# Sums of probabilities by products with ones, division after the weighing, and biases and small loads moved to other engines and queues

### Which function is being tuned?

```python
def attention(q, k, v):            # q = layernorm(x), k = v = context
    qh, kh, vh = split(q @ Wq + bq), split(k @ Wk + bk), split(v @ Wv + bv)
    logits = mask(einsum('bhqd,bhkd->bhqk', qh, kh) / 4)
    out = einsum('bhqk,bhkd->bhqd', softmax(logits), vh)
    return merge(out) @ Wo + bo

def lowprec_linear(x, w, b):
    return einsum('bsk,nk->bsn', block_quant(x, 3, 32), block_quant(w, 3, 32)) + b

x = x + tanh(g_xattn) * attention(layernorm(x), ctx, ctx)
h = gelu(lowprec_linear(layernorm(x), w_fc, b_fc))
x = x + tanh(g_ffn) * lowprec_linear(h, w_proj, b_proj)
```

### What does the change do?

- ScalarE's exponentials no longer sum. TensorE weighs a tile of ones and zeros with the same transposed probabilities that weigh the values, which gives each head's sum in the 16 rows where its attention lies. VectorE inverts these sums (2 x 154 a partition) and multiplies the attention by them, and ScalarE adds the value bias in a pass from SBUF to SBUF.
- bq is added by ScalarE as it spreads the queries (eight activations a batch where there were four), with a scaled bias made once.
- bo, times its gate, is added to the rows by an accumulating transfer from GpSimd's queue.
- The row loads of the feed-forward biases and their placing go from GpSimd's and SyncE's queues to ScalarE's; the load of bo goes to SyncE's, bq to ScalarE's, the gates to the front of ScalarE's.
- The written-out orders of all engines are new; at the start, for instance, the first hidden products stand ahead of the first batch's queries.

```diff
+            def load_bo():
+                sp.dma_start(bo_rows[:, :], bo[None, :].broadcast_to([P, D])).then_inc(bo_in, 16)
-            def place_biases():
-                sp.wait_ge(blank, IDLE + 1)
-                sp.wait_ge(bias_split, 12)
...
-            load_ctx(); load_w(0); load_square(wo_sb, Wo, wo_in); load_x(0); load_w(1); load_w(2); load_w(3)
-            load_x(1); load_other_ctx(); load_square(wk_sb, Wk, wk_in); place_biases(); load_x(6); turn_w(0)
...
+            load_ctx(); load_bo(); load_w(0); load_square(wo_sb, Wo, wo_in); load_x(0); load_w(1); load_x(1)
+            load_other_ctx(); load_w(2); load_w(3); load_square(wk_sb, Wk, wk_in); turn_w(0)
+            load_square(wq_sb, Wq, wq_in); turn_w(1); load_x(6); turn_x(0); turn_w(2); load_x(2); turn_w(3); load_x(7)
...
-            def load_rows():
-                pool.dma_start(fc_rest[:, 0, :], b_fc.rearrange("(q m) -> q m", m=64)).then_inc(bias_in, 16)
-                pool.dma_start(proj_rest[:, 0, :], b_proj.rearrange("(q m) -> q m", m=64)).then_inc(bias_in, 16)
-                pool.dma_start(bo_rows[:, :], bo[None, :].broadcast_to([P, D])).then_inc(bo_in, 16)
-                pool.dma_start(bq_row[:, :], bq[None, :]).then_inc(bq_in, 16)
+            def add_bo(b):
+                pool.wait_ge(gbo_done, 1)
+                pool.wait_ge(rowsn_done, b + 1)
+                pool.dma_start(xin[:, ROWS_TILE[b]:ROWS_TILE[b] + 2, :], gated_bo[:, None, :].broadcast_to([P, 2, D]),
+                               accum_op=ALU.add).then_inc(bo_added[b], 16)
...
                 for c in range(KC):
                     for k in range(KC):
-                        mm(q_ps[:, c, :], wq_sb[:, k, c * P:(c + 1) * P], rowsT[:, k, :], start=(k == 0), stop=False)
-                    last = mm(q_ps[:, c, :], bq_row[:, c * P:(c + 1) * P], ones_f[:, :], start=False, stop=True)
+                        last = mm(q_ps[:, c, :], wq_sb[:, k, c * P:(c + 1) * P], rowsT[:, k, :], start=(k == 0),
+                                  stop=(k == KC - 1))
...
-                pe.wait_ge(probs_done, RB * b + BLOCKS.index(rb) + 1)
+                pe.wait_ge(exp_done, RB * b + BLOCKS.index(rb) + 1)
...
+            def weigh_ones(b):
+                pe.wait_ge(pT_sb, NU * (b + 1))
+                for c in range(KC):
+                    for half in range(2):
+                        for j in range(4):
+                            mm(den_ps[32 * j:32 * j + 32, c, :], ones_v[:, half:half + 2, :],
+                               probsT0[:, 8 * c + 2 * j + half, 0:CTX], start=(half == 0), stop=False)
+                    for half in range(2):
+                        for j in range(4):
+                            last = mm(den_ps[32 * j:32 * j + 32, c, P:CTX], ones_v[0:R1, half:half + 2, :],
+                                      probsT1[:, 8 * c + 2 * j + half, 0:R1], start=False, stop=(half == 1))
+                last.then_inc(den_mm, 1)
...
-                    mm(wo_ps[:, t, :], ones_f[:, 0:P], bo_rows[0:1, :], start=True, stop=False)
                     for c in range(KC):
                         last = mm(wo_ps[:, t, :], attT[:, b, c, first:first + P], wo_sb[:, c, :],
-                                  start=False, stop=(c == KC - 1))
+                                  start=(c == 0), stop=(c == KC - 1))
...
+            def scale_bq():
+                act.wait_ge(masks_done, 1)
+                act.wait_ge(bkv_in, 48)
+                for c in range(KC):
+                    last = run(bq_mask[:, c, :], query_mask[:, :], ACT.Copy, scale=bq_sb[:, c:c + 1])
+                last.then_inc(bq_done, 1)
...
-                for j in range(4):
-                    last = run(qdiag[:, :, :, j, :], q_ps[:, :, :].rearrange("p c (n r) -> p c n r", r=32), ACT.Copy,
-                               scale=query_mask[:, j:j + 1])
+                for c in range(KC):
+                    for j in range(4):
+                        last = run(qdiag[:, c, :, j, :], q_ps[:, c, :].rearrange("p (n r) -> p n r", r=32), ACT.Identity,
+                                   bias=bq_mask[:, c, j:j + 1], scale=query_mask[:, j:j + 1])
...
                     last = run(probs[:, at:at + keys], in_ps[:, m // 2, m % 2 * keys:(m % 2 + 1) * keys],
-                               ACT.Exp, bias=neg_max[:, b, rb, m:m + 1], accum_out=den[:, b, rb, m:m + 1])
+                               ACT.Exp, bias=neg_max[:, b, rb, m:m + 1])
...
-                act.wait_ge(att_mm, b + 1)
-                for c in range(KC):
-                    last = run(attT[:, b, c, P:P + CTX], att_ps[:, c, :], ACT.Identity, bias=bv_sb[:, c:c + 1])
+                act.wait_ge(att_divided, b + 1)
+                for c in range(KC):
+                    last = run(attT[:, b, c, P:P + CTX], attT[:, b, c, P:P + CTX], ACT.Identity, bias=bv_sb[:, c:c + 1])
...
+                nc.vector.memset(ones_v[:, 0:3:2, :], 1.0).then_inc(blank, 1)
+                nc.vector.memset(ones_v[:, 1, :], 0.0).then_inc(blank, 1)
...
-            def invert_sums(b, i):
-                rb = BLOCKS[i]
-                dve.wait_ge(exp_done, RB * b + i + 1)
-                nc.vector.reciprocal(rden[:, b, rb, :], den[:, b, rb, :]).then_inc(rden_done, 1)
-
-            def scale_probs(b, i):
...
+            def invert_sums(b):
+                dve.wait_ge(den_mm, b + 1)
+                nc.vector.reciprocal(den_inv[:, :, :], den_ps).then_inc(den_inverted, 1)
+
+            def divide_att(b):
+                dve.wait_ge(att_mm, b + 1)
+                dve.wait_ge(den_inverted, b + 1)
+                tt(attT[:, b, :, P:P + CTX], att_ps, den_inv[:, :, :], ALU.mult).then_inc(att_divided, 1)
...
-                dve.wait_ge(rowsn_done, b + 1)
+                dve.wait_ge(bo_added[b], 16)
```

More of the change, by code:

```diff
@@ L77, in build @@
     IDLE = 1
+    BLANKS = 7
+    IDLE = 0
     Y_AFTER, Y_SPLIT = 9, 0
@@ L101, in build @@
         idle = sb("idle", [P, 512], BF16)
-        ones_f = sb("ones_f", [1, ROWS])
         wq_sb, wk_sb, wv_sb, wo_sb = (sb(n, [P, KC, D]) for n in ("wq_sb", "wk_sb", "wv_sb", "wo_sb"))
-        bk_sb, bv_sb = (sb(n, [P, KC]) for n in ("bk_sb", "bv_sb"))
-        bq_row = sb("bq_row", [1, D])
+        bk_sb, bv_sb, bq_sb = (sb(n, [P, KC]) for n in ("bk_sb", "bv_sb", "bq_sb"))
+        bq_mask = sb("bq_mask", [P, KC, 4])
         bo_rows, gated_bo = sb("bo_rows", [P, D]), sb("gated_bo", [P, D])
@@ L128, in build @@
         qdiag = sb("qdiag", [P, KC, RB, 4, 32])
-        neg_max, den, rden = (sb(n, [P, B, RB, 4]) for n in ("neg_max", "den", "rden"))
+        neg_max = sb("neg_max", [P, B, RB, 4])
         probs = sb("probs", [P, 4 * sum(KEYS)])
@@ L173, in build @@
         x_in, ctx_rows_in = sems("x_in", len(SEGS)), sems("ctx_rows_in", 2)
-        wk_in, wq_in, wv_in, wo_in, bkv_in, bq_in, bo_in, gates_in, bias_in = (
-            sem(n) for n in ("wk_in", "wq_in", "wv_in", "wo_in", "bkv_in", "bq_in", "bo_in", "gates_in", "bias_in"))
+        wk_in, wq_in, wv_in, wo_in, bkv_in, bo_in, gates_in, bias_in = (
+            sem(n) for n in ("wk_in", "wq_in", "wv_in", "wo_in", "bkv_in", "bo_in", "gates_in", "bias_in"))
         w_in = sems("w_in", 4)
-        x1_in = sems("x1_in", len(SEGS))
+        x1_in, bo_added = sems("x1_in", len(SEGS)), sems("bo_added", B)
         stored = sems("stored", 2)
@@ L186, in build @@
             sem(n) for n in ("ctxT_tr", "ctxT_sb", "mean_mm", "mean_sb", "resm_mm", "res_done"))
-        a_bn_done, a_mv_done, a_ve_done, a_rstd_done, a_shift_done, rowsn_done, rowsT_tr, rowsT_sb = (
-            sem(n) for n in ("a_bn_done", "a_mv_done", "a_ve_done", "a_rstd_done", "a_shift_done", "rowsn_done", "rowsT_tr",
-                             "rowsT_sb"))
+        a_bn_done, a_mv_done, a_ve_done, a_rstd_done, a_shift_done, rowsn_done, bq_done, rowsT_tr, rowsT_sb = (
+            sem(n) for n in ("a_bn_done", "a_mv_done", "a_ve_done", "a_rstd_done", "a_shift_done", "rowsn_done", "bq_done",
+                             "rowsT_tr", "rowsT_sb"))
         k_mm, kT_sb, v_mm, v_sb, q_mm, qT_sb = (sem(n) for n in ("k_mm", "kT_sb", "v_mm", "v_sb", "q_mm", "qT_sb"))
@@ L192, in build @@
             sem(n) for n in ("score_mm", "max_done", "exp_done", "rden_done", "probs_done", "pT_tr", "pT_sb"))
-        att_mm, att_sb, wo_mm, resa_done = (sem(n) for n in ("att_mm", "att_sb", "wo_mm", "resa_done"))
+        att_mm, den_mm, den_inverted, att_divided, att_sb, wo_mm, resa_done = (
+            sem(n) for n in ("att_mm", "den_mm", "den_inverted", "att_divided", "att_sb", "wo_mm", "resa_done"))
         x1_done, mv_done, ve_done, rstd_done, shift_done, xn_done = (
@@ L305, in constants @@
                                         base=DH - 1, pattern=[[DH, 4]], channel_multiplier=-1).then_inc(const_done, 1)
-                for a, value in ((ones_b, 1.0), (ones_f, 1.0), (minus_half, -0.5), (eps, EPS)):
+                for a, value in ((ones_b, 1.0), (minus_half, -0.5), (eps, EPS)):
                     nc.gpsimd.memset(a[:, :], value).then_inc(filled, 1)
```

(107 more changed lines are left out.)

112 lines of the change are left out of this document (17 added, 95 removed).

### Where does the old version spend its time?

How to read it: one execution, slowest core, us unless ns; L and a number is a source line. 1 busy time by engine, 2 the same in 40 slices (tenths; PEclk the granted TensorE clock), 3 DMA queues, 4 the chain that set the end, 5 groups by cost and what they waited for, 6 DMA issues and landing times.

```text
span 223.3 us, 3826 instructions
## 1 busy us (share of the span) xinstructions
PE 177.8 (80%) x1269; PEld 112.0 (50%) x1269; DVE 196.4 (88%) x447; ACT 128.8 (58%) x367; POOL 35.9 (16%) x65
## 2 busy tenths in 40 slices
PE   7544659987298999769999983999997899909743
PEld 2222457544164755546675562565666455505522
DVE  7459696899988999999998999995599999899981
ACT  2201355779999645669836969763398953511200
POOL 7073114243037000202004100000200000300000
PEclk9885556999679999958999999699999999976978
DMA  4994946986861955752330454270042455226673
GB/s 107 253 359 106 226 146 119 188 167 141 143 156 48 155 118 141 115 124 48 109 81 1 93 143 95 48 189 3 0 98 47 94 144 141 47 47 164 144 165 118
DMA packets 62223, 26.99 MB, mean 121 GB/s; under 512 B 48243, under 2 KB 61915, under 8 KB 62203
## 3 DMA queue, kind: packets, MB, share of 16 engines
q1 hardware_dynamic: 58026, 23.45, 43.5%
q0 software_dynamic: 3072, 3.02, 8.8%
q10 hardware_dynamic: 1104, 0.27, 0.5%
HBM read 8.11 MB, written 4.19 MB: 55 GB/s over the span
## 4 chain that ended last, share of the span: by engine, by line
DVE 34%; PE 28%; issue 12%; ACT 9%; DMA 7%; POOL 7%; SPq 2%; DVEq 0%; POOLq 0%; ACTq 0%
DVE h_amax L898 6%; PE fc_ps L526 5%; DVE hqi L916 5%; ACT probs L645 4%; DVE hq L925 4%; DMA proj_rest<-in_L_ffn_b_proj 4%; PE fc_ps L524 3%; PE upper L507 3%; DMA xin<-in_x 2%; DVE neg_max L804 2%; DVE probs L822 2%; DVE xqi L884 2%; POOL rstd L344 2%; PE y_ps L543 2%; PE lower L443 2%
## 5 line engine op out<-in xcount | busy, mean ns | idle before, releaser
L679 ACT ACTIVATE h<-fc_ps 128x512 f32<-128x512 f32 x64 | 38.2, 633 | 27.5 <-PE fc_ps L526 27.2
L543 PE MATMUL y_ps<-wprojT,hqT 128*128 128x256 bf16 x256 | 38.1, 299 | 7.7 <-DMA hqT<-hq 7.7
L916 DVE TENSOR_TENSOR hqi<-h,h_inv 128x1024 int16<-128x1024 f32 x32 | 39.1, 1222 | 0.0
L526 PE MATMUL fc_ps<-wfcT,xqT 128*128 128x512 bf16 x128 | 39.1, 386 | 0.0
L898 DVE TENSOR_REDUCE h_amax<-h 128x32 f32<-128x1024 f32 x32 | 39.0, 1218 | 0.0
L543 PEld LDWEIGHTS y_ps<-wprojT,hqT 128*128 128x128 bf16 x256 | 26.7, 106 | 15.5 <-DMA hqT<-hq 9.8
L524 PE MATMUL fc_ps<-bias,ones_b 96*128 96x512 bf16 x64 | 25.2, 393 | 3.2 <-ACT h L679 3.1
L925 DVE TENSOR_TENSOR hq<-hqi,h_pow 128x1024 bf16<-128x1024 int16 x32 | 22.1, 689 | 0.0
L342 POOL TENSOR_TENSOR ve<-mv,eps 128x4 f32<-128x4 f32 (+1 forms) x9 | 5.5, 611 | 101.6 <-DVE mv L846 101.6
L669 ACT ACTIVATE xn<-xin,shift,rstd 128x256 f32<-128x256 f32 x32 | 16.9, 609 | 5.3 <-DVE shift L852 5.3
L526 PEld LDWEIGHTS fc_ps<-wfcT,xqT 128*128 128x128 bf16 x128 | 12.8, 100 | 12.5 <-issue 1.1
(11 more groups left out here) (137 smaller groups left out, 340.2 us busy)
## 6 DMA issues: line engine op xcount, KB each, us to landing
xin<-in_x SPq DMA_DIRECT2D x8, 256.0 KB, 4.0
xin<-in_x SPq DMA_DIRECT2D x4, 512.0 KB, 4.8
xin<-res_mean POOLq DMA_DIRECT2D x4, 512.0 KB, 6.4
out<-result SPq DMA_DIRECT2D x8, 256.0 KB, 2.4
out<-result SPq DMA_DIRECT2D x4, 512.0 KB, 3.2
wfc_raw<-in_L_ffn_w_fc SPq DMA_DIRECT2D x2, 512.0 KB, 9.4
wproj_raw<-in_L_ffn_w_proj SPq DMA_DIRECT2D x2, 512.0 KB, 11.7
xin<-res_mean POOLq DMA_DIRECT2D x3, 256.0 KB, 4.5
```

Source lines behind the costliest of these rows:

```text
L526: last = mm(fc_ps[i][:, :], xqT[:, s % 2, KC * t + c, :], wfcT[:, 4 * i:4 * i + 4, c, :], start=False, stop=(c == KC - 1))
L543: last = mm(y, hqT[:, n % TBUF, c, :], wprojT[:, c, :], start=False, stop=(c == HC - 1))
L679: run(h[:, n % HBUF, i * HALF:(i + 1) * HALF].rearrange("p (n w k) -> p n k w", w=BLK, k=PAIR), fc_ps[i][:, :].rearrange("p (n k w) -> p n ...
L916: tt(pairs(hqi[:, n % 2, :]), pairs(h[:, n % HBUF, :]), over_block(h_inv[:, n % HBUF, :]), ALU.mult)\
```

### What were the times without the change?

| | |
|---|---|
| median of 3 runs | 225.57 us (223.94 to 226.43) |
| the profiled execution's own time | 225.06 us |
| its span | 223.3 us |
| TensorE products, busy | 177.8 us (80%), 1269 instructions |
| TensorE weight loads, busy | 112.0 us (50%) |
| VectorE, busy | 196.4 us (88%), 447 instructions |
| ScalarE, busy | 128.8 us (58%) |
| of that, reads of the sums of the exponentials | 10.1 + 6.9 us, 80 instructions |
| GpSimd, busy | 35.9 us (16%) |
| chain that ended last, by engine | VectorE 34%, TensorE 28%, issue 12%, ScalarE 9%, DMA 7%, GpSimd 7% |
| 140 to 170 us | TensorE 30.00, VectorE 25.15 us busy |
| 195 to 223.3 us | TensorE 14.47, VectorE 22.51 us busy |
| mean granted TensorE clock | 0.881 of full |

### Did it help?

Run time went up by 1.8%.

| | before | after |
|---|---|---|
| median of 20 runs | 224.88 us | 228.84 us |
| lowest, highest | 223.3, 229.69 us | 226.79, 231.91 us |
| profiled execution, span | 223.3 us | 226.0 us |
| VectorE busy | 196.4 us | 195.0 us |
| ScalarE busy | 128.8 us | 126.2 us |

The ratio of the times is 1.018, with a 95% interval of 1.0153 to 1.0207: the change made the kernel slower. Some runs of most kernels fall in a slower state; a median here is over all runs of a kernel, and a ratio compares the runs in the faster state alone.

What follows compares the result with a forecast made beforehand. VectorE was taken to lead, busy 88% of the span, with TensorE full only around 140 to 170 us. The sum 225.6 - 2.5 (VectorE) - 5 (start) - 2 (ScalarE) gave 216 us, 8 times in 10 between 209 and 223.

Steps and rivals of the forecast that it cites:

- VectorE gains only about 2.5 us, since the long reciprocal takes 8.5 ns an element: VectorE's work: 15.9 us removed, less 2 for products, 0.5 for memsets and 11 for four 128x308 reciprocals, gains about 2.5 us.
- the 15.9 us of removed rows: VectorE work taken out: scaling the probabilities, 7.2 + 5.1 us, and twenty small reciprocals, 3.6 us.
- The start gives 5 us: At the start: VectorE's 2.9 us output-bias wait and SyncE's 2.1 us wait before loading attended rows go; 5 us counted.
- ScalarE's 17 us less of accumulator reads bring 2 us on the way to the transposes: From scores to transposes: ScalarE drops 17.0 us of accumulator reads, shortening that way; 2 us counted.
- TensorE gains and loses alike: On TensorE: products of ones cost at least 5.8 us; 5.4 us of bias products go, with those of the query bias.
- The way to end slower: the longer chain delays each batch by 2 us, near 229 us: Attention chain: added operations delay each batch some 2 us, both engines wait, start's gain lost, near 229 us; slower: 0.06.

### Why was the prediction wrong?

I predicted 216 us, between 209 and 223, and 0.83 for faster; the kernel took 228.84 us where the kernel before took 224.88, 1.8% slower.

**The main cause of the loss** is TensorE's new fixed order in the first batch. It puts the first keys behind a hidden tile, and most of the first probabilities behind an output tile, whose transposing transfers land after 7.25 and 8.88 us. TensorE waits 4.7 and 4.8 us for them, the first attention residual comes 7.6 us later than before, and VectorE is idle for 8.8 us between 45 and 80 us, where it had been idle for 1.9. With that piece of the order alone changed, and the transfers as late as ever, the kernel took 224.72 us: the loss is gone. The waits also cost clock: after the second the granted clock was 0.56 from 67.7 to 73 us, and eight transposes took 1.91 us instead of 1.05.

Point by point:

- *VectorE gains only about 2.5 us, since the long reciprocal takes 8.5 ns an element.* That the long reciprocal decides was right; that the gain came out near was luck. The reciprocals of 128x308 took 2.07 us each and not 2.7, about 6.2 ns an element beyond the 144 ns of a one-element operation. (The 8.5 ns were a misreading: the 34 ns between one element and four are for three more, which would make 11.3.) Taking 8.3 us for the reciprocals, 1.9 for the multiplications and 0.2 for the memsets from the 15.9 us of removed rows would leave a gain of 5.5 us, but VectorE's busy time fell by 1.4. The rows overlap their neighbours: the busy times of VectorE's groups add up to 227.6 us before, where the engine was busy for 196.4, and to 218.5 us after, where it was 195.0. So the many small operations freed less than their rows say. With copies in place of the reciprocals (the inversion left out) the kernel took 222.04 us, so that the reciprocals are worth some 6 us: without their length the change would have been a gain in spite of the stall. The Trainium skill, in "VectorE: DVE Perf Modes", section "First, the fixed hardware budget", says that the reciprocal is an iterative division with a repeat count of 8. At the 0.96 GHz that the page gives in "Specifications", an estimate is 2.6 us for 308 elements. The trace agrees that it is several times the price of a multiplication (464 ns), but with 2.07 us it is below that, and the measurement decides.
- *The start gives 5 us.* VectorE's idle time in the first 45 us fell by 5.0 us, as predicted. **The step that failed is the next one: that what is won at the start stays won.** I summed waits that go away without asking which transfers the earlier work would run into and what stands behind them. In the next 35 us VectorE lost 7.0 us.
- *ScalarE's 17 us less of accumulator reads bring 2 us on the way to the transposes.* Those reads mostly overlapped with the exponentials: successive ones began 0.37 us apart with them and 0.27 without. ScalarE's busy time fell by 2.6 us only, with eight activations for the queries where there were four, 5.3 us more. In the first batch nothing of it could show, since two thirds of the transposes waited for a transfer; in the others no run separates it.
- *TensorE gains and loses alike.* Its busy time went from 177.8 to 176.2 us. Right: the products of ones cost 5.8 + 2.6 us, and 5.4 us of output-bias and 4.6 us of query-bias products went.
- *The way to end slower: the longer chain delays each batch by 2 us, near 229 us.* The time was right and the mechanism mostly not. The first batch was 7.6 us late, through TensorE's queue, and the others 2.9, 2.8 and 2.3 us, less than the first. Only with the new functions in the old orders did the long chain show: 236.20 us, with TensorE waiting 13.3 us for the divided attention.
- *Not foreseen: the addresses.* The removed and added tiles moved the sources and targets of the transposing transfers by 800 bytes. With a spacer alone that undid it the changed kernel took 225.38 us. With the bias alone back on TensorE, and four accumulating transfers fewer, it took 224.59 us. Each alone brings back about what the altered order alone does (224.72 us); the order and the spacer together took 222.91 us, which the runs do not separate from the order alone. The likely account is that they make the transfers later, and that the order makes lateness cost.

### What carries over to other kernels?

A gain at the start of a fixed schedule can be lost where an in-order queue has independent work behind a transfer that comes late: for each transfer on which TensorE waits, look at what stands behind it, and move what does not need it ahead. Price an operation by its elements before it is moved from many small calls to few long ones; here a reciprocal took four times a copy of its size. Do not count the rows of many small operations in full, where the sum of an engine's rows exceeds its busy time. When a change adds or drops tiles, compare the start addresses of all tiles that transfers read or write, since a difference there can look like an effect of the change.

### What did the runs show of the hardware?

- The shortest transposing transfer of a rounded hidden tile (hqT) lands after 2.7 us where its tiles begin at a multiple of 256 bytes, and after 3.0 us where they begin 224 bytes past one, in both kernels. With the output bias back on TensorE they began 96 bytes past one, and the shortest took 3.0 us too; these three offsets are all that ran, so at which step the landing changes is not shown. The share of the DMA engines' time that SyncE's queue takes goes from 48.5% to 44.9% with the spacer, at the same 23.58 MB. The Trainium skill, in "DMA: Bandwidth & Descriptors", section "How a descriptor splits into AXI transactions", says that a transaction must start from a 256-byte boundary, so that a transfer that begins elsewhere fetches bytes it does not use. It does not speak of transposing transfers there; the landings agree in direction.
- A total of waits says little without its place: TensorE waited 17.1 us for hqT in the changed kernel and 15.8 us in the one with the first batch's order altered, which was 4 us faster.
